# Spreading the values of an RWKV scan with 32-row matrices made early by GpSimd

## What was changed

The matrix for j takes only row group j // 4 of v: rows 32g to 32g + 31, with j % 4 choosing one of four matrices of 32 rows; the same four, for each of the four row groups, are held in one tile of 128x512. GpSimd makes them at the start with a memset and four selects in the space of `aw`, ScalarE casts them once during the first FFN, and the load of `aw` waits for that cast. The four casts after the first FFN go. The parts of v now lie in `turned_sb`, and the memsets of their pads move behind the last down product.

```diff
--- before.py
+++ after.py
@@ -180,7 +180,6 @@
         xx = in_raw((K, SEQ))
         xm = {"v": in_raw((K, SEQ)), "k": in_raw((K, SEQ)), "r": in_raw((K, P)), "g": in_raw((K, P))}
         ks = in_raw((K, P + 1))
-        v_hi, v_lo = sb("v_hi", [P, K, P + 1], F32R), sb("v_lo", [P, K, P + 1], F32R)
 
         aw = sb("aw", [P, len(MIX) + 1, K, C])
         x = sb("x", [P, 2, C])
@@ -195,7 +194,17 @@
         turned_sb = sb("turned_sb", [P, 2, TR, WIDE], F32R)
         it_hi, it_lo = turned_sb[:, 0], turned_sb[:, 1]
 
-        spread = turned_sb[:].rearrange("p a r w -> p (a r w)").rearrange("p (j m) -> p j m", j=D)
+        v_hi, v_lo = (turned_sb[:, i].rearrange("p r w -> p (r w)")[:, 0:K * (P + 1)].rearrange("p (k t) -> p k t", k=K)
+                      for i in range(2))
+        QUAD = 32
+        spread_sb = sb("spread_sb", [P, QUAD // HEADS, P], F32R)
+        spread_raw = aw[:, 0].rearrange("p k c -> p (k c)").rearrange("p (q i h) -> p q i h", q=QUAD // HEADS, h=HEADS)
+
+        def spread(j):
+
+            g, q = divmod(j, QUAD // HEADS)
+            rows = slice(g * QUAD, (g + 1) * QUAD)
+            return rows, spread_sb[rows, q, :]
 
         eps = sb("eps", [P, 1])
         warm = sb("warm", [P, TABLE_LOADS])
@@ -291,7 +300,8 @@
         v_mm, k_mm, r_mm, g_mm, kpre_mm, vpre_mm = (sem(f"{n}_mm") for n in ("v", "k", "r", "g", "kpre", "vpre"))
         v_out, k_out, r_out, g_out, kpre_out, vpre_out = (
             sem(f"{n}_out") for n in ("v", "k", "r", "g", "kpre", "vpre"))
-        spread_done, v_hi_done, v_lo_done = (sem(n) for n in ("spread_done", "v_hi_done", "v_lo_done"))
+        spread_set, spread_done, v_hi_done, v_lo_done = (
+            sem(n) for n in ("spread_set", "spread_done", "v_hi_done", "v_lo_done"))
         rs_last = sem("rs_last")
         vb_done, kv_done, scan_done, rs_done, sum_done = (
             sem(n) for n in ("vb_done", "kv_done", "scan_done", "rs_done", "sum_done"))
@@ -343,6 +353,7 @@
             sp.dma_start(cst[:, C_ROUTE_END:], c_d[:, C_ROUTE_END:]).then_inc(c_loaded, 16)
             sp.dma_start(power_t[:], decay_rows_d).then_inc(rows_loaded, 16)
             sp.dma_start(power_c[:], times_d).then_inc(times_loaded, 16)
+            sp.wait_ge(spread_done, 1)
             sp.dma_start(aw[:], aw_d).then_inc(aw_loaded, 16)
 
             sp.wait_ge(ffn_added, 3)
@@ -357,8 +368,12 @@
 
             nc.gpsimd.memset(decay_t[:, :, 0:1], 0.0).then_inc(dt_set, 1)
 
-            for part in (v_hi, v_lo):
-                nc.gpsimd.memset(part[:, :, 0:1].bitcast(F32), 0.0).then_inc(pads_set, 1)
+            nc.gpsimd.memset(spread_raw, 0.0).then_inc(spread_set, 1)
+            for g in range(P // QUAD):
+                pool.wait_ge(spread_set, g + 1)
+                nc.gpsimd.affine_select(out=spread_raw, in_=spread_raw, pattern=[[-HEADS, QUAD // HEADS], [0, D], [-1, HEADS]],
+                                        compare_op=ALU.not_equal, fill=1.0, base=-g * QUAD,
+                                        channel_multiplier=1).then_inc(spread_set, 1)
 
             for i in POOL_PIECES:
                 off, n = piece_at(i)
@@ -397,6 +412,9 @@
                 nc.gpsimd.tensor_scalar(v_mixed[:, k, :], aw[:, MIX.index("v"), k, :], par("tm_v", k), None,
                                         ALU.mult).then_inc(v_mixed_done, 1)
 
+            pool.wait_ge(down_done, STEPS_1)
+            for part in (v_hi, v_lo):
+                nc.gpsimd.memset(part[:, :, 0:1].bitcast(F32), 0.0).then_inc(pads_set, 1)
             wait_all_split(pool)
             nc.gpsimd.memset(ks[:, :, 0:1], 0.0).then_inc(pads_set, 1)
 
@@ -555,6 +573,8 @@
             it_high(2)
             silu(4)
             it_high(3)
+            act.wait_ge(spread_set, 1 + P // QUAD)
+            nc.scalar.copy(spread_sb[:].rearrange("p q (i h) -> p q i h", h=HEADS), spread_raw).then_inc(spread_done, 1)
             piece_high(10)
             for s in range(5, STEPS_1):
                 silu(s)
@@ -565,24 +585,12 @@
             load_table(2, ACT.Sqrt)
 
 
-            def spread_matrices(part):
-
-                act.wait_ge(down_done, STEPS_1)
-                js = slice(part * D // 4, (part + 1) * D // 4)
-                nc.scalar.copy(spread[:, js].rearrange("p j (i h) -> p j i h", h=HEADS),
-                               ident.rearrange("p (j h) -> p j h", h=HEADS)[:, js].unsqueeze(2).broadcast_to(
-                                   [P, D // 4, D, HEADS])).then_inc(spread_done, 1)
-
-            spread_matrices(0)
-            spread_matrices(1)
             norm_root(N_A0)
             norm_root(N_A1)
-            spread_matrices(2)
 
             wait_all_split(act)
             act.wait_ge(h_turned, 3)
             nc.scalar.copy(ha[:, :, P + 1:SEQ + 1], by_k(half(T[0], 0))).then_inc(ha_done, 1)
-            spread_matrices(3)
             load_table(1, ACT.Exp)
             decays()
 
@@ -1147,8 +1155,9 @@
                     pe.wait_ge(scan_done, b - len(VB) + 1)
                 for u in range(UB):
                     out = half(VB[b % len(VB)], u)
-                    nc.tensor.matmul(out, spread[:, b * UB + u, :], v_hi[:, :, 0:P], start=True, stop=False)
-                    mm = nc.tensor.matmul(out, spread[:, b * UB + u, :], v_lo[:, :, 0:P], start=False, stop=True)
+                    rows, ones = spread(b * UB + u)
+                    nc.tensor.matmul(out, ones, v_hi[rows, :, 0:P], start=True, stop=False)
+                    mm = nc.tensor.matmul(out, ones, v_lo[rows, :, 0:P], start=False, stop=True)
                 mm.then_inc(vb_done, 1)
 
             def sum_heads(b):
@@ -1227,7 +1236,7 @@
             own_values_project(U[0], v_mm)
             pe.wait_ge(xm_done, K)
             own_project("k", U[1], k_mm)
-            pe.wait_ge(spread_done, 4)
+            pe.wait_ge(spread_done, 1)
             pe.wait_ge(v_hi_done, 1)
             pe.wait_ge(v_lo_done, 1)
             spread_v(0)
```

## The computation

```python
x = x + 0.5 * ffn(layernorm(x))        # routed: 16 experts of 176, top 6, and 2 shared
x = x + attention(layernorm(x))
x = x + 0.5 * ffn(layernorm(x))

# attention, H = 16 heads of D = 16; xk, xv, xr, xg mix each token with the one before
r, k, v = xr @ Wr.T, xk @ Wk.T, xv @ Wv.T
g, w = sigmoid(xg @ Wg.T), exp(-exp(time_decay))
for t:                                  # per head, S is 16 x 16
    kv = k[t][:, None] * v[t][None, :]
    o[t] = r[t] @ (S + u[:, None] * kv)
    S = w[:, None] * S + kv
y = layernorm((o * g) @ Wo.T)
```

## The kernel as it stood

| | before |
|---|---|
| median of 3 runs | 139.34 us (138.67 to 139.74) |
| the profiled execution's own time | 139.17 us |
| its span, slowest core | 137.4 us (cores 135.3 to 137.4) |
| busy over the span | PE 124.8 us, DVE 91.5, ACT 62.3, POOL 52.1 |
| chain that ended last | PE 66%, DVE 13%, POOL 7%, ACT 4%, DMA 4%, issue 3% |
| granted clock, mean | 0.985 on the profiled core; in 40 slices of 3.4 us "9", but "5" in the ninth |
| busy between 74 and 81 us | PE 6.33 us, DVE 5.58, ACT 5.62, POOL 1.58 |

### One profiled run, no edit

One profiled execution on the slowest core, in us unless ns is written; L12 is line 12 of the kernel. 1 busy time (PEld: TensorE's weight loads), 2 busy tenths in 40 slices (PEclk: granted clock), 3 DMA queues, 4 the chain that ended last, 5 costly groups with the idle time before them and its releaser, 6 DMA issues.

```text
span 137.4 us, 2364 instructions; the slowest of 8 cores (135.3 to 137.4 us)
## 1 busy us (share of the span) xinstructions
PE 124.8 (91%) x866; PEld 116.9 (85%) x866; DVE 91.5 (67%) x183; ACT 62.3 (45%) x114; POOL 52.1 (38%) x50
## 2 busy tenths in 40 slices
PE   5499999199999999999998899998798999999992
PEld 5389999199999999999998699987498888888991
DVE  0664889994997996666746769999463796312341
ACT  3665653904557636564229876930005432231220
POOL 2007624607465324653255227886700004331210
PEclk9999999959999999999999999999999999999999
DMA  4999991002987673497000000000000000000001
GB/s 98 218 272 260 305 320 56 0 2 69 341 235 229 199 205 107 124 260 300 3 5 0 0 0 0 5 2 0 2 0 0 0 5 0 0 0 0 5 0 38
DMA packets 4475, 12.60 MB, mean 92 GB/s; under 512 B 752, under 2 KB 1520, under 8 KB 4336
## 3 DMA queue, kind: packets, MB, share of 16 engines
q1 hardware_dynamic: 4176, 12.25, 30.5%
q10 hardware_dynamic: 288, 0.20, 0.5%
HBM read 12.32 MB, written 0.13 MB: 91 GB/s over the span
## 4 chain that ended last, share of the span: by engine, by line
PE 66%; DVE 13%; POOL 7%; ACT 4%; DMA 4%; issue 3%; ACTq 0%; POOLq 0%; DVEq 0%
PE Y L1010 8%; PE Y L1011 7%; PE Y L1012 7%; PE G L1056 4%; DMA ident<-in_ident 4%; PE U L1056 4%; POOL raw L419 4%; PE G L1010 4%; PE U L1010 3%; PE G L1012 3%; PE G L1011 3%; PE U L1012 3%; PE U L1011 3%; PE G L1060 2%; PE U L1060 2%
## 5 line engine op out<-in xcount | busy, mean ns | idle before, releaser
L708 DVE TENSOR_TENSOR inter<-sil,U 128x512 f32<-128x512 f32 (+2 forms) x21 | 13.2, 628 | 19.4 <-PE T L1072 10.4
L1010 PE MATMUL Y<-w_hi,turned_sb 128*128 128x256 f32 x75 | 22.3, 298 | 3.4 <-DVE turned_sb L725 3.3
L493 ACT ACTIVATE sil<-G 128x512 f32<-128x512 f32 (+2 forms) x21 | 11.6, 552 | 27.3 <-PE G L1012 17.7
L694 DVE TENSOR_TENSOR w_lo<-raw,w_hi 128x1024 fp32r<-128x1024 f32 (+2 forms) x17 | 21.4, 1286 | 1.8 <-ACT w_hi L486 1.8
L1011 PE MATMUL Y<-w_hi,turned_sb 128*128 128x256 f32 x75 | 21.6, 288 | 0.0
L1012 PE MATMUL Y<-w_lo,turned_sb 128*128 128x256 f32 x75 | 21.6, 288 | 0.0
L382 POOL TENSOR_TENSOR sil<-sil,cb 128x512 f32<-128x512 f32 (+1 forms) x9 | 14.3, 1587 | 18.5 <-ACT sil L493 18.5
L486 ACT CAST w_hi<-raw 128x1024 fp32r<-128x1024 f32 (+2 forms) x20 | 19.0, 964 | 2.8 <-DMA raw<-in_w 2.7
L1010 PEld LDWEIGHTS Y<-w_hi,turned_sb 128*128 128x128 f32 x75 | 14.6, 195 | 4.0 <-DVE turned_sb L725 4.0
L382 POOL TENSOR_TENSOR sil<-sil,comb 128x512 f32<-128x512 f32 (+1 forms) x5 | 5.4, 1075 | 26.8 <-DVE comb L814 14.8
L366 POOL TENSOR_TENSOR w_lo<-raw,w_hi 128x1024 fp32r<-128x1024 f32 (+1 forms) x4 | 9.6, 2391 | 15.6 <-ACT w_hi L486 15.6
(11 more groups left out here) (180 smaller groups left out, 292.2 us busy)
## 6 DMA issues: line engine op xcount, KB each, us to landing
raw<-in_w SPq DMA_DIRECT2D x15, 512.0 KB, 5.8
aw<-in_aw SPq DMA_DIRECT2D x1, 1280.0 KB, 9.0
raw<-in_w SPq DMA_DIRECT2D x3, 384.0 KB, 6.2
raw<-in_w SPq DMA_DIRECT2D x3, 256.0 KB, 2.9
cst<-in_consts SPq DMA_DIRECT2D x1, 514.5 KB, 5.6
x<-in_x ACTq DMA_DIRECT2D x1, 128.0 KB, 3.1
x<-in_x SPq DMA_DIRECT2D x1, 128.0 KB, 2.9
power_t<-in_decay_rows SPq DMA_DIRECT2D x1, 128.0 KB, 5.5
```

Of the source, the lines that this page charges most:

```text
L493: nc.scalar.activation(sil[:, s % SR, 0:n], G[s % 2][:, 0:n], ACT.Silu).then_inc(sil_done, 1)
L694: nc.vector.tensor_tensor(piece(w_lo, i), src, piece(w_hi, i).bitcast(F32), ALU.subtract).then_inc(lo_done, 1)
L708: nc.vector.tensor_tensor(inter[:, s % NR, 0:n], sil[:, s % SR, 0:n], U[s % 2][:, 0:n], ALU.mult).then_inc(inter_done, 1)
L1010: nc.tensor.matmul(out, m_h, w_h, start=first, stop=False)
```

## On the chip

The edit cost 1.5% of the run time.

| | before | after |
|---|---|---|
| median of 4 runs | 139.25 us (138.67 to 139.74) | 141.46 us (140.62 to 141.74) |
| ratio | | 1.015, 95% interval 1.0109 to 1.0192 |
| the profiled execution's own time | 139.17 us | 140.62 us |
| busy over the span | PE 124.8, POOL 52.1, ACT 62.3 us | PE 126.7, POOL 55.7, ACT 60.7 us |
| span by core | 135.3 to 137.4, median 136.2 us | 137.5 to 138.8, median 138.05 us |

A forecast was written before the change was run, and what follows sets the result against it. Around the change, PE was taken to wait for the values' high and low parts, not the spread matrices. Only 0.1 us of ScalarE's saving counted: 139.34 - 0.1 = 139.2 us, range 138.4 to 140.2.

The forecast's parts named there:

- The step that failed: Spread products in the scan: still 32 with as many columns, so no change in time, whether 32 rows or 128.
- The rival of the low clock: Quarter-row products count as less work, clock falls to 1.2 GHz in a 3.4 us slice: 141.0 us; over 1% slower, 0.11.
- ScalarE's freed time: After the first FFN, dropping the fourth cast frees some 0.6 us; 0.5 is lost to neighbours, 0.1 us reaches the scan.
- The early work: At the start, GpSimd's selects and memset take at most 8 us within its 8.95 us wait; ScalarE's 0.6 us cast nearly hidden.

## Afterwards

### Why the prediction was wrong

**The main cause.** The kernel became slower, by 1.5% (139.25 to 141.46 us), because the spread products (those with the matrices of ones and zeros) went from 128 rows to 32 between products that stay at 128. Each change of height costs TensorE about 0.19 us, there are 16 of them, two for each of the 8 batches, and TensorE already fed VectorE there with little to spare. With the height alone put back to 128 rows, all else as changed (it leaves out the choice of the row group), the scan from VectorE's first product to its gate product took 17.40 us, as in the kernel before, in place of 19.1. With the height alone cut to 32 rows in the kernel before, it took 19.05 us. With the two heights in turn, so that half as many products were short but 32 changes took the place of 16, it took 21.77 us. So the loss goes by the changes and not by the short products.

**The step that failed.** The prediction gave the spread products' time no change, since they stay 32 with as many columns, whether their operands have 32 rows or 128. Their own durations did stay (0.28 us) and so did their spacing inside a group (0.12 us, behind a first one of 0.20 to 0.22). What changed is the spacing to their neighbours: 0.17 to 0.19 us more at each end of a group. 16 changes of 0.19 us are 3.0 us of PE time, and 1.7 us of them reach the end of the scan. The rest falls where PE had time to spare: its waits for GpSimd near the end of the scan went from 0.49 and 0.57 us to one of 0.43. That these waits and VectorE's work hide the whole rest is a reading and was not measured term by term. The trace of before held a warning: PE was busy for 21.3 of the 23 us from 81 to 104, so time added to it there was unlikely to be free.

The Trainium skill states a mechanism, in "TensorEngine Tiling (Array Packing)", Key Properties: "Changing tiling mode (not just tile) drains the TensorE". This case fits it: behind a change, the load of the next stationary operand began with its product, at 89.38 us, where between products of one height it began 0.12 us ahead. The trace shows this and the 0.19 us for a change either way, not the drain itself. With 64 rows the scan took 19.06 to 19.08 us, the same as with 32.

**The rival of the low clock** was the strongest way to slower in the prediction: short products count as less work and the clock falls to 1.2 GHz. Its time, 141.0 us, is near the one measured, but it did not happen. In the scan the granted clock was 1.00 on all eight cores, before and after, which is the level of 2.4 GHz. Over the whole span, the cores of the kernel after had a mean granted clock of 0.972 and those of the kernel before 0.980, by dips ahead of the middle stage, where the products are the same in both; over all executions on record the cores left in the readings had 0.977 and 0.978. That the number is near is chance.

**What ScalarE's freed time would bring.** The prediction said that of the 0.6 us of the last cast only 0.1 us reaches the scan, since the high part of v then waits for its product. The first half held: ScalarE now waits 0.40 us for that product, and the high part starts 6.60 us after VectorE's sum, before 6.61. The gain of 0.1 us did not come, and 0.1 us was lost instead. GpSimd's add of the prefix keys, set free earlier by ScalarE, now runs beside VectorE's scaling of the decays. That pair of instructions takes 1.08 us in place of 0.62: its first took 0.34 us, and its second, which began beside the add, 0.82. The low part of v comes 7.12 us after the sum in place of 7.00. With the products at 128 rows and one cast of 0.6 us put back on ScalarE, the stretch ahead of the scan, from VectorE's sum to its first product, went back from 8.53 to 8.44 us.

**The early work** was foreseen. GpSimd's four selects took 4.79 us, within the 8 us allowed, and ended before 7 us; its first piece then waited 3.82 us for ScalarE, where before it waited 8.95. ScalarE's new cast, 0.62 us at 35.10, stood in front of a cast that had waited 0.68 us for a DMA. The first FFN ended at 71.9 to 73.2 us, before at 71.4 to 73.5.

**What stays open.** The stretch from VectorE's sum behind the first FFN to its gate product grew by 1.8 us; the medians of the whole differ by 2.2 us, and the interval of the ratio allows 1.5 to 2.7. With the products put back to 128 rows and all else as changed, the mean span of a core was 136.4 us, against 136.1 before and 138.5 after. So most of the loss goes back with the height, and whether some 0.2 us were lost elsewhere was not settled.

### What to carry to other kernels

Before a product is cut to fewer rows, look at what stands next to it in TensorE's order: a short product saves no time by its height, and each change of height adds about 0.19 us, so leave it at 128 rows with zeros. To put all short ones together would save changes too, but no run here tried it. Casts that an engine does in time in which it would otherwise wait are not worth a change on TensorE's side: three of the four here cost nothing, and the fourth held back work that was in VectorE's way when it came sooner. Where an engine is set free, look at what it releases next, and beside whose work that falls.

### What the runs showed of the hardware

- A change between products of 128 and of 32 rows put 0.31 us between starts in place of 0.12, in both directions; the load of the stationary operand then no longer ran ahead of its product. A change to 64 rows cost the scan as much as one to 32 (19.06 to 19.08 us against 19.05 to 19.06).
- A 32-row product of 256 columns takes as long as one of 128 rows, 0.28 us, and its load 0.18 us in place of 0.19.
- A pair of VectorE scalings within SBUF (128x256 float32) took 1.08 us in place of 0.61 while a GpSimd add of 0.77 us ran beside it, with no wait between them. The first took 0.34 us; the second took 0.82 and ended 0.15 us behind the end of the add (80.40 and 80.25 us). The Trainium skill, in "GPSIMD Engine Reference", Specifications, names SBUF interfaces that GpSimd shares with VectorE, with contention for VectorE instructions in a 2-port mode or with two SBUF inputs. This case agrees in that the one engine's work held up the other's; whether the scaling runs in such a mode is not shown here.
- A GpSimd select over 128x512 float32 took 1.09 us; four in a row, each waiting for the one before, took 4.79 us.
